# Expert routing in bf16 parts, four token lists made ahead, and the expert stage written out

## The chip, the cores and the metric

The kernel runs on one core of a Trainium2 chip. A core has TensorE (PE, matmuls into PSUM), VectorE (DVE), ScalarE (ACT), GpSimd (POOL, here mostly the issuer of indirect DMAs) and SyncE (SP, the issuer of plain DMAs). The metric is device time in microseconds, and lower is better.

## What is computed

Four batches of 1024 tokens with 128 channels go through four layers, each on the layer norm of its input and added to it: causal attention with 16 heads, a mixture of experts, an attention over channels, and the mixture of experts once more with the same weights. The change lies in the mixture of experts alone:

```python
scores = (x_flat @ Wg.T).T                        # 8 experts x 4096 tokens
top_vals, token_idx = jax.lax.top_k(scores, capacity)   # capacity = 4096 / 8 = 512
token_w = jax.nn.softmax(top_vals, axis=-1)
xg = x_flat[token_idx]                            # 8 x 512 x 128
h = silu(einsum('eic,ehc->eih', xg, W1)) * einsum('eic,ehc->eih', xg, W3)   # 256 wide
y = einsum('eih,ech->eic', h, W2) * token_w[..., None]
out = zeros_like(x_flat).at[token_idx.reshape(-1)].add(y.reshape(-1, c))
```

Each expert picks its own 512 tokens, so a token may be picked by several experts or by none.

## The kernel before

The program is written engine by engine, with semaphores between the engines; what stands in an engine's queue runs in that order. The mixture of experts is `experts(l)` on each engine, run for layer 0 and layer 1.

**Scores and threshold.** The scores of all experts lie as one tile `sc`: 128 partitions are 8 experts times 16 chunks of 256 tokens. The 512th largest score of each expert is found digit by digit on the bits of the number. In one round (`digit`, `counts`) VectorE counts for three candidate thresholds how many scores of each partition reach them (L930, three operations with an accumulator, into `count`), TensorE adds the 16 chunks of an expert with the block matrix `same` (`total`, L1491), and VectorE picks the digit and sets the next thresholds (L957 to L963). Seventeen totals belong to this search; two more (18 and 19) sum the tokens above and equal to the threshold, and the softmax. In layer 0 the transposes of the expert weights (`prepare`, L1505) stand between these totals in TensorE's queue. SP loads the raw weights of two experts for them, ScalarE copies the result out (L1218), SP stores it, and then loads the next two.

**Token lists.** VectorE turns the marks into running counts, `prefix` (a token's place in its expert's list), and `in_chunk`, which tells for each of the 512 places in which chunk it lies (L991). For expert e, `rows_of` keeps the rows of that expert (L998), `prefixes` multiplies them with `in_chunk` on TensorE (L1532, four blocks of 128 places by 256 tokens), and `indices` counts on VectorE how many running counts don't pass each place (L1013). With the chunk's offset (`chunk_at`, from the matmuls at L1569) that is the token's number, `idx` (L1017). `token_weights` (L1539) and `weights` (L1025) pick the softmax weight of each place in the same way. Lists and weights share PSUM banks 5 and 7, so each waits until VectorE has read the other.

**Expert.** POOL gathers the 512 rows with four indirect DMAs (`gather`, L707, into one of two buffers). TensorE transposes them (L1546) and forms both products (L1553, L1554); ScalarE applies silu (L1229), VectorE multiplies (`gate`, L1037), TensorE forms the last product (`down`, L1562), ScalarE scales it by the token weights into `ysb` (L1235), and POOL adds it into DRAM with four indirect DMAs (`scatter`, L716). Scatters may meet in a token, so each waits for the one before. `idx` also has two buffers; the gate copies it to `idx_out` for the scatter (L1034), after a wait for an earlier scatter.

**Order.** The lists of experts 0 and 1 are made ahead. The list of expert e + 2 is made inside expert e: its prefix matmuls stand between the two products of expert e in TensorE's queue. POOL's queue is gather 0, 1, 2, scatter 0, gather 3, scatter 1, and so on up to gather 7, scatter 5, scatter 6, scatter 7. Experts 2 to 5 run in a loop of two experts on POOL, VectorE and TensorE (2 to 7 on ScalarE), with registers in the semaphore values.

Of the kernel before, what the change touches and what calls it, by code (L numbers as in the profile page):

```python
# [123 lines left out]
def hybrid_kernel(nc, x, qkv_w, qkv_b, out_w, out_b, gain, w_q, w_k, w_v, w_o, Wg, W1, W2, W3, out):  # L124
# [5 lines left out]
    def sem(name):  # L130
        return nc.alloc_semaphore(name)
# [56 lines left out]
    def over_a(where, shape, dt=FP32):  # L188
# [32 lines left out]
    own_chunk = sb("own_chunk", [P, E])  # L221
# [4 lines left out]
    count = sb("count", [P, 3])  # L226
    thr = sb("thr", [P, 3], I32)
# [15 lines left out]
    local = [sb(f"local{h}", [P, 4]) for h in range(2)]  # L243
    idx = [sb(f"idx{h}", [P, 4], U32) for h in range(2)]
    wsel = sb("wsel", [P, E, 4])
    idx_out = [sb(f"idx_out{h}", [P, 4], U32) for h in range(2)]
    xg = [over_a("p1", [4, D]) for h in range(2)]
    xgT = over_a("p1", [512])
    sg = over_a("p0", [2, 512])
    gT = over_a("p0", [2, 512])  # L250
    ysb = [over_a("p2", [4, D]) for h in range(2)]
    taken["p2"] = 0
# [25 lines left out]
    ps = nc.alloc_psum_tensor("ps", [P, 8, 512], FP32)  # L278
    RING, NRING, OB = 4, 3, 7
# [32 lines left out]
        "local_ok", "wtok_ok", "wtok_ps", "wsel_ok", "idx_ok", "idx_out_ok", "xg_ps", "xg_sb", "h_ps", "sg_ok", "g_ok", "y_ps", "y_sb",  # L312
        "scat")}
    halves = {n: [sem(f"ex_{n}{h}") for h in range(2)] for n in ("xn_st", "gath", "w_in")}

    class Layer:


        def __init__(self, l):
# [16 lines left out]
            self.prefix_ps, self.prefix_ps_0 = shared["prefix_ps"], 8 * l  # L336
            self.local_ok, self.local_ok_0 = shared["local_ok"], 8 * l
            self.wtok_ok, self.wtok_ok_0 = shared["wtok_ok"], 8 * l
# [3 lines left out]
            self.idx_out_ok, self.idx_out_ok_0 = shared["idx_out_ok"], 8 * l  # L342
# [9 lines left out]
            self.gath, self.gath_0 = halves["gath"], 64 * E // 2 * l  # L352
# [16 lines left out]
    with nc.Block() as block:  # L369
# [170 lines left out]
        def _(gp):  # L540
# [77 lines left out]
            link(keep(same[:], [[16, E], [0, NCH]], 15, -1))  # L618

# [77 lines left out]
            def experts(l):  # L697
# [5 lines left out]
                def gather(e1, h):  # L703
                    gp.wait_ge(f.idx_ok, f.idx_ok_0 + e1)
                    gp.nop().then_inc(seen, 1)
                    for k in range(4):
                        gp.indirect_dma_start(xg[h][:, k, :], None, xn_dram,  # L707
                                              bass.IndirectOffsetOnAxis(ap=idx[h][:, k:k + 1], axis=0)).then_inc(f.gath[h], 16)
# [969 lines left out]
```

## Time and profile before

| | us |
|---|---|
| three timed runs, median (lowest to highest) | 1031.9 (1028.83 to 1032.97) |
| the profiled execution, its own time | 1035.62 |
| its span, first to last instruction | 1033.9 |
| PE busy | 738.9 (71%) |
| DVE busy | 674.8 (65%) |
| ACT busy | 430.9 (42%) |
| POOL busy | 356.4 (34%) |

Attention fills the first 550 us. The first mixture of experts runs from about 560 to 744 us (counting to 609, lists and experts behind it), the attention over channels follows, and the second mixture of experts runs from about 848 us to the end. The shares of busy time are means over these stages, so the rows are read within a stage: what ended a wait there, and in which order things stand on an engine. TensorE's clock has two levels, 1.2 GHz (0.50 in the rows) and 2.4 GHz (1.00).

### The profile page before, as it was taken

How to read it: one execution, taken by the hardware profiler on the slowest of the kernel's cores; microseconds unless marked ns; L12 is line 12 of the kernel's file. 1: busy time of each engine (PE TensorE's matmuls, PEld its weight loads, DVE VectorE, ACT ScalarE, POOL GpSimd, SP SyncE). 2: the span in 40 equal slices, each digit the busy share in tenths (PEclk: the TensorE clock that was granted, in tenths of full speed). 3: DMA queues.
4: the chain of work that ended last, by engine and by line, in shares of the span. 5: the costliest groups of instructions: out<-in, count | busy, mean ns of one | idle time of the engine just before them, and what ended most of it. 6: DMA issues, size and time to landing. Idle time of an engine off the chain costs nothing.

```text
span 1033.9 us, 17044 instructions
## 1 busy us (share of the span) xinstructions
PE 738.9 (71%) x5754; PEld 423.1 (41%) x5754; DVE 674.8 (65%) x1907; ACT 430.9 (42%) x655; POOL 356.4 (34%) x526
## 2 busy tenths in 40 slices
PE   5628999998999899989875546987166662369861
PEld 4314334443434444443234434665045541246541
DVE  6639799997999799989625764542067567645520
ACT  3611677775777477757661101222133320012220
POOL 6762222222222322232200003787450000027885
PEclk9955999998999899999897557998678675569996
DMA  4730011121111201120017420443410060003432
GB/s 122 168 105 15 32 43 43 43 89 43 42 44 64 68 27 44 61 71 28 12 36 213 161 84 20 85 71 57 67 38 1 0 191 3 0 21 81 73 56 25
DMA packets 65423, 63.25 MB, mean 61 GB/s; under 512 B 7995, under 2 KB 54085, under 8 KB 65349
## 3 DMA queue, kind: packets, MB, share of 16 engines
q1 hardware_dynamic: 54084, 53.89, 17.6%
q0 software_dynamic: 11264, 8.40, 6.1%
q8 instruction: 43, 0.70, 0.3%
q14 instruction: 32, 0.25, 0.1%
HBM read 35.40 MB, written 26.48 MB: 60 GB/s over the span
## 4 chain that ended last, share of the span: by engine, by line
PE 35%; DVE 27%; issue 13%; POOL 12%; DMA 5%; ACT 4%; SPq 2%; DVEq 0%; POOLq 0%; ACTq 0%
DVE blockmax L837 13%; PE ps L1403 11%; PE ps L1387 5%; PE ps L1351 5%; POOL out_dram L716 4%; POOL acc_dram L716 4%; POOL probs L707 3%; DVE over L930 3%; ACT probs L1185 3%; PE ps L1532 2%; PE ps L1491 2%; DMA out_dram<-probs,idx_out 1%; DVE negmax L847 1%; PE ps L1607 1%; SPq L398 1%
## 5 line engine op out<-in xcount | busy, mean ns | idle before, releaser
L837 DVE TENSOR_REDUCE blockmax<-ps 128x4 f32<-128x512 f32 x576 | 359.3, 682 | 58.7 <-PE ps L1351 32.9
L1185 ACT ACTIVATE probs<-ps 128x1024 f32<-128x1024 f32 (+3 forms) x384 | 291.9, 809 | 160.2 <-PE ps L1387 153.7
L1351 PE MATMUL ps<-ka,qa 48*128 48x256 bf16 (+3 forms) x960 | 202.7, 307 | 26.2 <-DMA ka<-k_dram 14.0
L1403 PE MATMUL ps<-probs,vaug 128*32 128x512 f32 (+3 forms) x1536 | 169.0, 512 | 12.4 <-ACT probs L1185 5.6
L544 POOL TENSOR_SCALAR_AFFINE_SELECT probs<-probs 128x512 f32<-128x512 f32 x128 | 81.3, 637 | 276.8 <-ACT probs L1185 276.7
L1387 PE MATMUL ps<-qa,ka 51*128 51x512 bf16 (+3 forms) x768 | 151.2, 337 | 1.8 <-ACT probs L1185 1.4
L707 POOL DMA_INDIRECT probs<-xn_dram,idx x64 | 62.1, 970 | 250.7 <-DVE idx L1017 142.7
L1387 PEld LDWEIGHTS ps<-qa,ka 51*128 51x128 bf16 x768 | 47.1, 94 | 135.8 <-ACT probs L1185 107.4
L1351 PEld LDWEIGHTS ps<-ka,qa 48*128 48x128 bf16 x960 | 82.2, 97 | 47.6 <-DVE blockmax L837 31.5
L1355 PE MATMUL ps<-halves_cut,halves_id 64*128 64x128 bf16 x512 | 99.5, 227 | 0.0
L1357 PE MATMUL ps<-halves_cut,halves_id 64*128 64x64 bf16 x512 | 88.2, 195 | 0.0
L1491 PE MATMUL ps<-count,same 128*128 128x3 f32 x76 | 21.6, 354 | 65.2 <-DVE over L930 55.9
L1226 ACT ACTIVATE probs<-ps 128x512 f32<-128x512 f32 x16 | 9.6, 599 | 123.8 <-PE ps L1546 123.8
L1355 PEld LDWEIGHTS ps<-halves_cut,halves_id 64*128 64x128 bf16 x512 | 49.3, 100 | 16.8 <-issue 0.2
L716 POOL DMA_INDIRECT out_dram<-probs,idx_out x32 | 50.3, 1572 | 14.3 <-issue 8.5
L716 POOL DMA_INDIRECT acc_dram<-probs,idx_out x32 | 50.2, 1569 | 14.4 <-issue 8.5
L1357 PEld LDWEIGHTS ps<-halves_cut,halves_id 64*128 64x128 bf16 x512 | 48.7, 101 | 13.8 <-issue 3.6
L1025 DVE SCALAR_TENSOR_TENSOR picked<-slot_row,local,ps 128x256 bf16<-128x256 f32 x64 | 27.0, 477 | 36.5 <-PE ps L1539 36.5
L1403 PEld LDWEIGHTS ps<-probs,vaug 128*32 128x32 f32 x1536 | 31.4, 109 | 46.4 <-issue 23.4
L1491 PEld LDWEIGHTS ps<-count,same 128*128 128x128 f32 x76 | 18.9, 309 | 71.3 <-DVE over L930 60.3
L1235 ACT ACTIVATE probs<-ps,wsel 128x128 f32<-128x128 f32 x64 | 18.3, 368 | 69.6 <-PE ps L1562 69.6
L1532 PE MATMUL ps<-AO 128*128 128x256 f32 x128 | 37.7, 447 | 12.1 <-DVE AO L998 8.0
(242 smaller groups left out, 1117.4 us busy)
## 6 DMA issues: line engine op xcount, KB each, us to landing
o_dram<-osum SPq DMA_DIRECT2D x16, 256.0 KB, 2.0
xn_dram<-probs SPq DMA_DIRECT2D x16, 256.0 KB, 2.4
q_dram<-split SPq DMA_DIRECT2D x32, 96.0 KB, 1.8
k_dram<-split SPq DMA_DIRECT2D x32, 96.0 KB, 1.9
qa<-q_dram SPq DMA_DIRECT2D x32, 96.0 KB
ka<-k_dram SPq DMA_DIRECT2D x32, 96.0 KB
V<-wp_dram SPq DMA_DIRECT2D x8, 384.0 KB, 3.2
AO<-wp_dram SPq DMA_DIRECT2D x8, 384.0 KB, 3.2
```

The costliest lines, as they stand in the source:

```text
L544: return gp.affine_select(out=out, in_=out, pattern=pattern, base=base, channel_multiplier=mult, compare_op=op, fill=fill)
L707: gp.indirect_dma_start(xg[h][:, k, :], None, xn_dram, bass.IndirectOffsetOnAxis(ap=idx[h][:, k:k + 1], axis=0)).then_inc(f.gath[h], 16)
L716: gp.indirect_dma_start(accs[l], bass.IndirectOffsetOnAxis(ap=idx_out[h][:, k:k + 1], axis=0), ysb[h][:, k, :], None, compute_op=ALU.add). ...
L837: dve.tensor_reduce(blockmax[c][:, maxima_at(c, n):maxima_at(c, n) + 4], bank.rearrange("p (k c) -> p k c", k=4), AX.X, ALU.max).then_inc( ...
L1185: act.activation(probs[t % NP][:, 2 * pr:2 * pr + 2, off:512], ps[:, 2 * pr:2 * pr + 2, off:512], ACT.Exp, scale=SCALE).then_inc(exp_ok, 1)
L1351: ins = pe.matmul(bank[:, at * P:(at + k) * P], qa[par][mine, jp, qb * P:(qb + 1) * P], ka[par][mine, jp, kb * P:(kb + k) * P], start=True ...
L1355: pe.matmul(bank[:, last:last + P], halves_id[low:low + 64, 0:P], halves_cut[low:low + 64, :], start=False, stop=False)
L1357: ins = pe.matmul(bank[:, last + 64:last + P], halves_id[low:low + 64, 64:64 + P], halves_cut[low:low + 64, 0:64], start=False, stop=True)
L1387: ins = pe.matmul(ps[:, 2 * pr + jj, off:512], ka[g % NQ][mine, pr, kb * P:(kb + 1) * P], qa[g % NQ][mine, pr, 512 * c + off:512 * c + 512 ...
L1403: ins = pe.matmul(ps[32 * j:32 * j + 32, OB, off:512], vaug[g % 2][:, kb, j, V_FROM[c]:V_FROM[c] + 32], probs[t % NP][:, slot, off:512], s ...
L1491: return pe.matmul(ps[:, 6, 0:3], same[:], count[:], start=True, stop=True)
L1532: ins = pe.matmul(row_of(k), in_chunk[:, k * P:(k + 1) * P], prefix_e[h][:], start=True, stop=True)
```

## The change

1. The counts of a search round go to `tally` in bf16, and `total` uses a bf16 copy of the block matrix, `same_b`, for all totals but 18 and 19. Counts up to 256 are exact in bf16.
2. The chunk rows are written in bf16 (`chunk_rows`), and ScalarE makes the fp32 copy `in_chunk` for the token weights. The running counts of an expert are split into a high and a low bf16 part, so that `prefixes` has eight bf16 matmuls in place of four fp32 ones, a pair adding up in PSUM. It signals after each block, and `indices` starts after two.
3. The lists of experts 0 to 3 are made ahead of the first expert, lists 1 and 3 in banks 2 and 4; the list of expert e + 4 is made inside expert e. `idx` holds all experts, so `idx_out` and its wait go.
4. There are four gather buffers instead of two. POOL's order of gathers and scatters is the same.
5. The loops over experts are written out on all four engines.

```diff
+    tally, same_b = sb("tally", [P, 3], BF16), sb("same_b", [P, P], BF16)
-    prefix_e = [over_a("AO", [CH]) for h in range(2)]
+    prefix_e = [over_a("AO", [2, CH], BF16) for h in range(2)]
+    chunk_rows = sb("chunk_rows", [P, 4 * P], BF16)
+    NX, AHEAD, FIRST = 4, 3, 4
+    xg = [over_a("p1", [4, D]) for i in range(NX)]
...
+    def list_rows(e, k):
+        bank = (2, 4)[k // 2] if e < FIRST and e % 2 else (5, 7)[k // 2]
+        return ps[:, bank, (k % 2) * CH:(k % 2 + 1) * CH]
...
+            gp.tensor_copy(same_b[:], same[:])
+            gp.memset(count[:], 0.0)
...
+                def gather(e):
+                    gp.wait_ge(f.idx_ok, f.idx_ok_0 + e + 1)
+                    if e >= NX:
+                        gp.wait_ge(f.xg_ps, f.xg_ps_0 + e - NX + 1)
...
-                    gp.wait_ge(f.idx_out_ok, f.idx_out_ok_0 + e + 1)
...
+                for e in range(AHEAD):
+                    gather(e)
+                for e in range(E):
+                    scatter(e)
+                    if e + AHEAD < E:
+                        gather(e + AHEAD)
...
-                                                accum_out=count[:, j:j + 1])
+                                                accum_out=tally[:, j:j + 1])
...
-                dve.scalar_tensor_tensor(in_chunk[:], slot_row[:], start[:], passed[:], ALU.is_ge,
+                dve.scalar_tensor_tensor(chunk_rows[:], slot_row[:], start[:], passed[:], ALU.is_ge,
...
+                    dve.tensor_scalar(hi, prefix[:, 1:1 + CH], own_rows[:, e:e + 1], None, ALU.mult).then_inc(f.rows_ok, 1)
+                    dve.wait_ge(f.rows_ok, f.rows_ok_0 + e + 1)
+                    dve.scalar_tensor_tensor(lo, prefix[:, 1:1 + CH], own_rows[:, e:e + 1], hi, ALU.mult,
+                                             ALU.subtract).then_inc(f.prefix_ok, 1)
...
+                    for k in range(4):
+                        dve.wait_ge(f.prefix_ps, f.prefix_ps_0 + 4 * e + 2 * (k // 2) + 2)
...
-                    if not isinstance(e, int) or e >= 2:
-                        dve.wait_ge(f.scat, f.scat_0 + (e - 1) * 64)
-                    dve.tensor_copy(idx_out[h][:], idx[h][:]).then_inc(f.idx_out_ok, 1)
...
+                for e in range(FIRST):
+                    indices(e)
+                    if e + 2 < FIRST:
+                        rows_of(e + 2)
...
+                act.wait_ge(f.chunks_ok, f.chunks_ok_0 + 1)
+                act.activation(in_chunk[:], chunk_rows[:], ACT.Copy).then_inc(f.rows_f_ok, 1)
...
+                    if not isinstance(value, int) or value < 18:
+                        return pe.matmul(ps[:, 6, 0:3], same_b[:], tally[:], start=True, stop=True)
...
+                        for part in range(2):
+                            ins = pe.matmul(list_rows(e, k), chunk_rows[:, k * P:(k + 1) * P], prefix_e[e % 2][:, part, :],
+                                            start=(part == 0), stop=(part == 1))
+                        ins.then_inc(f.prefix_ps, 1)
...
+                for e in range(2, FIRST):
+                    pe.wait_ge(f.local_ok, f.local_ok_0 + e - 1)
+                    prefixes(e)
```

TensorE in layer 0 before, from the end of the counting to the first expert (`AO` is the fp32 chunk rows and an expert's rows, `count` the third sum, `probs` the gathered rows):

```order
L1520 MATMUL ps<-count,ahead 128x3
L1532 MATMUL ps<-AO 128x256 x4
L1569 MATMUL ps<-own_chunk,AO 128x8 x4
L1532 MATMUL ps<-AO 128x256 x4
L1491 MATMUL ps<-count,same 128x3
L1539 MATMUL ps<-AO 128x256 x8
L1546 MATMUL ps<-ident,probs 128x128 x4
```

The same piece now (`AO` is an expert's rows in two bf16 parts):

```order
L1524 MATMUL ps<-count,ahead 128x3
L1534 MATMUL ps<-AO,chunk_rows 128x256 x8
L1573 MATMUL ps<-own_chunk,chunk_rows 128x8 x4
L1534 MATMUL ps<-AO,chunk_rows 128x256 x24
L1495 MATMUL ps<-count,same 128x3
L1542 MATMUL ps<-AO 128x256 x8
L1550 MATMUL ps<-ident,probs 128x128 x4
```

Four lists stand ahead of the token weights of experts 0 and 1 (L1542, L1539 before) where there were two.

VectorE at the same place before (`V` holds the running counts, `beyond` and `local` belong to `indices`):

```order
L998 TENSOR_SCALAR AO<-V,own_rows 128x256 x2
L1043 COPY chunk_at<-ps 128x4x8
L1013 TENSOR_SCALAR beyond,local<-ps,slot_col 128x256 x4
L1017 TENSOR_TENSOR idx<-local,chunk_at 128x4
L1013 TENSOR_SCALAR beyond,local<-ps,slot_col 128x256 x4
L1017 TENSOR_TENSOR idx<-local,chunk_at 128x4
L1047 TENSOR_TENSOR V<-V 128x256
```

And now, from the low part of expert 1's rows to the list of expert 1:

```order
L1011 SCALAR_TENSOR_TENSOR AO<-V,own_rows,AO 128x256
L1023 TENSOR_SCALAR beyond,local<-ps,slot_col 128x256 x4
L1029 COPY chunk_at<-ps 128x4x8
L1031 TENSOR_TENSOR idx<-local,chunk_at 128x4
L1009 TENSOR_SCALAR AO<-V,own_rows 128x256
L1011 SCALAR_TENSOR_TENSOR AO<-V,own_rows,AO 128x256
L1023 TENSOR_SCALAR beyond,local<-ps,slot_col 128x256 x4
```

The rows of an expert are two operations now (L1009, L1011), the copy of the chunk offsets stands behind the first count, and two further lists follow before the weights begin (L1056, L1047 before).

## Rows read from the trace of the kernel before

**Rows 1.** The chain that ended last, from 640 to 745 us, by line.

```profile
by line: POOL acc_dram L716 36.6%; issue 28.6%; POOL probs L707 17.6%; DMA acc_dram<-probs,idx_out 9.4%; DMA X<-acc_dram 3.9%; PE ps L1532 1.7%; DVE beyond L1013 1.6%; PE ps L1554 1.6%; PE ps L1553 1.2%; POOLq L725 0.2%; DVE idx_out L1034 0
```

**Rows 2.** POOL's timeline, both layers: start, duration, operation, idle before and releaser.

```profile
623.56 1.16 POOL L707 DMA_INDIRECT probs<-xn_dram,idx  x1 [75.21 <-issue]
...
630.13 0.94 POOL L707 DMA_INDIRECT probs<-xn_dram,idx  x1 [0.30 <-issue]
...
647.73 0.94 POOL L707 DMA_INDIRECT probs<-xn_dram,idx  x1 [14.15 <-issue]
...
652.74 1.64 POOL L716 DMA_INDIRECT acc_dram<-probs,idx_out  x1 [0.30 <-issue]
...
660.26 1.02 POOL L707 DMA_INDIRECT probs<-xn_dram,idx  x1 [0.30 <-issue]
...
672.90 1.02 POOL L707 DMA_INDIRECT probs<-xn_dram,idx  x1 [0.30 <-issue]
...
938.78 1.63 POOL L716 DMA_INDIRECT out_dram<-probs,idx_out  x1 [0.30 <-issue]
```

**Rows 3.** ScalarE's timeline: the scaled output copies of experts 0, 1; layer 1, expert 0.

```profile
646.53 1.14 ACT L1235 ACTIVATE probs<-ps,wsel 128x128 f32<-128x128 f32 x4 [2.91 <-PE ps L1562]
...
656.90 1.14 ACT L1235 ACTIVATE probs<-ps,wsel 128x128 f32<-128x128 f32 x4 [2.92 <-PE ps L1562]
...
932.86 1.15 ACT L1235 ACTIVATE probs<-ps,wsel 128x128 f32<-128x128 f32 x4 [2.92 <-PE ps L1562]
```

**Rows 4.** Timeline of one counting round in layer 0.

```profile
602.21 0.58 PE L1491 MATMUL ps<-count,same 128*128 128x3 f32 x2 [2.10 <-DVE over L930]
...
602.83 0.16 DVE L957 SCALAR_TENSOR_TENSOR dig_v<-ps,dig_f 128x3 f32<-128x3 f32 x1 [0.53 <-PE ps L1491]
...
604.89 0.59 PE L1491 MATMUL ps<-count,same 128*128 128x3 f32 x2 [2.10 <-DVE over L930]
```

**Rows 5.** TensorE's timeline in attention, bf16 matmuls at the low clock.

```profile
238.67 0.31 PE L1355 MATMUL ps<-halves_cut,halves_id 64*128 64x128 bf16 x1
238.78 0.26 PE L1357 MATMUL ps<-halves_cut,halves_id 64*128 64x64 bf16 x1
```

**Rows 6.** Timeline of the counting in layer 0: a late total, and transposes waiting.

```profile
579.94 0.16 DVE L957 SCALAR_TENSOR_TENSOR dig_v<-ps,dig_f 128x3 f32<-128x3 f32 x1 [1.24 <-PE ps L1491]
...
595.67 1.54 PE L1505 MATMUL ps<-ident,V 128*128 128x128 f32 x6 [1.40 <-DMA V<-in_L_ffn_W_dram]
```

**Rows 7.** Timeline of the lists in layer 0, all engines.

```profile
612.42 0.49 DVE L988 SCALAR_TENSOR_TENSOR V<-V,allow 128x256 f32<-128x256 f32 x1
...
613.85 0.75 DVE L991 SCALAR_TENSOR_TENSOR AO<-slot_row,start,AO 128x512 f32<-128x512 f32 x1
...
615.07 3.75 PE L1532 MATMUL ps<-AO 128*128 128x256 f32 x8 [4.01 <-DVE AO L998]
618.62 1.72 PE L1569 MATMUL ps<-own_chunk,AO 128*128 128x8 f32 x8
...
622.36 0.16 DVE L1017 TENSOR_TENSOR idx<-local,chunk_at 128x4 uint32<-128x4 f32 x1
...
628.02 0.42 DVE L1047 TENSOR_TENSOR V<-V 128x256 f32<-128x256 f32 x1
...
630.17 0.62 DVE L1004 TENSOR_SCALAR AO<-AO,own_rows 128x256 f32<-128x256 f32 x2
630.67 3.64 PE L1539 MATMUL ps<-AO 128*128 128x256 f32 x8 [1.13 <-DVE AO L1004]
...
636.11 1.99 PE L1539 MATMUL ps<-AO 128*128 128x256 f32 x8 [1.79 <-DVE picked L1025]
```

**Rows 8.** POOL's timeline near the start, the wait behind its constants.

```profile
82.24 0.20 POOL L651 CAST nsplit<-negmax 128x16 bf16<-128x16 f32 x1 [12.33 <-DVE negmax L847]
```

**Rows 9.** Stretches of 2 us: PE busy, granted clock, DMA share, GB/s.

```profile
632.00:634.00 2.00, 2.00 (x6) 0.50 0.13 37
634.00:636.00 2.00, 0.32 (x1) 0.98 0.12 33
```

More of the change, by code:

```diff
@@ L251, in hybrid_kernel @@
     ysb = [over_a("p2", [4, D]) for h in range(2)]
+    xgT = over_a("p2", [512])
     taken["p2"] = 0
@@ L1053, in experts @@
                 link(dve.tensor_scalar(wtok[:], ew[:], rz[:], None, ALU.mult))
-                weights_of(0, 0)
-                weights_of(1, 1)
-                weights(0, 0)
-                weights(1, 1)
-                def pair(e0, more):
-                    for h in range(2):
-                        e = e0 + h
-                        if more:
-                            rows_of(e + 2, h)
-                            weights_of(e + 2, h)
-                        gate(e, h)
-                        if more:
-                            indices(e + 2, h)
-                            weights(e + 2, h)
-                pair(0, True)
-                with dve.Fori(1, E // 2 - 1) as i:
-                    pair(i * 2, True)
-                pair(E - 2, False)
+                weights_of(0)
+                weights_of(1)
+                weights(0)
+                weights(1)
+                for e in range(E):
+                    if e + FIRST < E:
+                        rows_of(e + FIRST)
+                    if e + 2 < E:
+                        weights_of(e + 2)
+                    gate(e)
+                    if e + FIRST < E:
+                        indices(e + FIRST)
+                    if e + 2 < E:
+                        weights(e + 2)
             experts(0)
@@ L1235, in expert @@
                         ins = act.activation(ysb[h][:, k, :], ps[:, 6, k * P:(k + 1) * P], ACT.Copy,
[L1236 removed]
+                                             scale=wsel[:, e, k:k + 1])
                     ins.then_inc(f.y_sb, 1)
[L1239 to L1243 removed]
+                for e in range(E):
+                    expert(e, e % 2)
             experts(0)
@@ L1588, in experts @@
-                pair(0)
-                with pe.Fori(1, E // 2 - 1) as i:
-                    pair(i)
-                for h in range(2):
-                    hidden(E - 2 + h, h, E // 2)
-                    down(E - 2 + h, h)
+                token_weights(1)
+                for e in range(E):
+                    hidden(e)
+                    if e + FIRST < E:
+                        pe.wait_ge(f.wsel_ok, f.wsel_ok_0 + e + 2)
+                        prefixes(e + FIRST)
+                    down(e, e % 2)
+                    if e + 2 < E:
+                        if e + FIRST < E:
+                            pe.wait_ge(f.local_ok, f.local_ok_0 + e + FIRST + 1)
+                        else:
+                            pe.wait_ge(f.wsel_ok, f.wsel_ok_0 + e + 2)
+                        token_weights(e + 2)
```

140 lines of the change are left out of this document (52 added, 88 removed).

## The prediction, made before the changed kernel ran

> **What bounds the kernel now.** I read the chain of work first, for the stretch of the first expert stage: from 640 to 745 us it is POOL's indirect DMAs, the scatters at L716 and the gathers at L707, with the pauses ("issue") between them [rows 1]. The timeline of POOL shows why: a gather of one expert is four DMAs, a scatter four more, and from the third gather (647.73) on they follow each other with 0.30 us between them. A gather starts at 660.26, the next at 672.90: 12.64 us per expert, and nothing but POOL's own work ends a wait there [rows 2]. TensorE needs less: the output copies of experts 0 and 1 start at 646.53 and 656.90, 10.37 us apart [rows 3]. So the stage's end is fixed by one moment, the start of the first scatter (652.74, in the second layer 938.78), and some 91 us (to about 744) follow it whatever the other engines do.
>
> What comes before that moment? The output of expert 0 is ready at 646.53 + 1.14 = 647.67, in layer 1 at 932.86 + 1.15 = 934.01 [rows 3]. POOL could scatter then, but its queue has gather 2 in front, which waited 14.15 us for its token list and runs from 647.73 until 0.30 us ahead of that scatter [rows 2]. That list is made on TensorE and VectorE inside expert 0. Ahead of all of it stand 18 counting rounds, in a strict circle VectorE, TensorE, VectorE.
>
> **The counting rounds.** A round lasts 604.89 - 602.21 = 2.68 us; VectorE stands 0.53 us for TensorE's 0.58 [rows 4]. Those are two fp32 instructions; in bf16 there is one. Its price is not in the trace: bf16 matmuls at the same low clock show 0.31 us for 128 columns and 0.26 for 64 [rows 5], so three columns come to about 0.21, and with its weight load I take 0.30, a saving of 0.28 per round. Bounds: 0 (it lasts as long) and 0.38 (0.58 - 0.21, no load).
>
> Layer 1 has 16 rounds that wait for TensorE this way: 16 x 0.28 = **4.5 us**. In layer 0 the totals share TensorE's queue with the transposes of the expert weights, which wait for raw weights (1.40 us at 595.67); the total behind one such batch keeps VectorE 1.24 us instead of 0.53 [rows 6]. These loads go round by ScalarE and SP, whose pace shorter rounds don't change. Only the rounds ahead of the second pair of weights (0.24 + 3 x 0.28 = 1.1) and the five behind the last pair (1.4) count: **2.5 us**.
>
> **The lists.** Times after the start of the chunk rows (613.85), layer 0, low clock [rows 7].
> - Before: 1.22 first prefix matmul; 3.75 us of them; chunk matmuls; first list at 8.67 (622.52 - 613.85); POOL gathers at 9.71; two lists done and the weights' chain begun at 14.17 (628.02); token weights of expert 0 on TensorE at 16.82.
> - Now: the high part costs VectorE 0.31 (half the 0.62 of the two at 630.17) and the low part one more operation, by the like at 612.42 0.49 us, so TensorE starts at about 1.7. Columns at the low clock: a 128-column bf16 matmul is followed 0.11 us later by the next [rows 5], so 256 columns take 0.22, and eight of them 1.9 us against 3.75. VectorE starts on the first half at 2.7, needs 1.7 and ends at 4.5; the copy of chunk offsets and the addition, 0.16 each or a little more, put list 0 at 5.0, gather 0 at 6.0. Three more lists follow at VectorE's pace, rows 0.9 and indices 1.7 with a short wait between: 7.7, 10.5, 12.4.
> So gathers 0 to 2 run back to back from 619.9 to 635 and leave the first scatter's way. The weights' chain starts at 12.4 instead of 14.17: two lists more, and yet 1.75 earlier, since TensorE's two fp32 passes are off it. Expert 0's prefix matmuls, between its two products, save another 0.25 (VectorE's gate is then last). The output of expert 0 comes 2.0 earlier, and POOL needs 1.0 from a semaphore to its first DMA (622.52 to 623.56):
> - layer 0: 652.74 - (647.67 - 2.0 + 1.0) = **6.0 us**
> - layer 1: 938.78 - (934.01 - 2.0 + 1.0) = **5.8 us**
>
> What is late next is the output of expert 0; POOL idles some 12 us between gather 2 and scatter 0. Then the 91 us are as before: same order, same DMAs, and TensorE, with 0.9 us less per expert, stays inside 12.64.
>
> **Edits costed at nothing.** The copied index lists and VectorE's wait for the scatter go: nobody on POOL's path waited for them. The wait of a gather for its buffer (four buffers) is for transposes done long before. ScalarE's copy of the chunk rows to fp32 (0.6) has till 15 after the chunk rows. POOL's two added constants (some 0.4 us, at 55 us) lie ahead of a wait of 12.33 us [rows 8]. Written-out loops: gathers in front of the loop (660.26) and in it (672.90) cost the same 1.02 with the same 0.30 ahead [rows 2]; I take 0, and at most 0.25 us per expert either way, 4 in sum.
>
> **The clock.** In the profiled execution TensorE went from 1.2 to 2.4 GHz at 634, at the end of the token weights of expert 0 [rows 9]; these took 3.64 us, those of expert 1 behind the rise 1.99 [rows 7]. In layer 1 it rose at the same place. With other gaps it may come one step later. If it misses the second token weights, a layer loses 1.65 and a little of the transposes, 2.0 us. I charge that to one of the two layers.
>
> The Trainium skill (TensorE: Matmul & The Clock Gate, "Part 1: The HAM clock gate") says that the array is throttled until sustained work releases it and falls back when idle. By that rule a change that halves the work of the lists can hold the clock low; the trace agrees so far that the clock was low through the counting and the prefix matmuls and rose at the end of a long run of fp32 work. By it the time is that of the first rival.
>
> **Sum.** 4.5 + 2.5 + 6.0 + 5.8 = 18.8, less 2.0 = 16.8. The profiled execution took 1035.62 us (span 1033.9), so 1018.8 there; the three timed runs are 3.7 lower in the median, and I take the gain from that: 1031.9 - 16.8 = **1015**.
>
> **Rivals.**
> 1. *The clock stays at 1.2 GHz into the products of expert 0, in both layers.* Each layer loses 1.65 at the token weights and about 2.5 on some 3 us of transposes and products at the ratio 3.64 / 1.99: 4.2. 1031.9 - 18.8 + 8.4 = 1021.5. For it: more gaps, lighter bursts. Against: the products are unbroken fp32 work, which raised it in both layers. 0.18.
> 2. *The four bursts raise it early and it stays.* Token weights of expert 0 at 1.99 too: 1031.9 - 18.8 - 3.3 = 1009.8. Against: VectorE's 2.6 us per list leave TensorE idle half the time. 0.08.
> 3. *The change doesn't do what it says: bf16 instructions last as long as fp32 ones.* No gain in counting; four lists then cost TensorE 4 x 3.75 and the chunk matmuls 1.5, so the weights' chain begins 5.2 later instead of 1.75 earlier. The first scatter is 1.2 and 1.4 later than before: 1034.5, no change. Against: [rows 5]. 0.08.
> 4. *VectorE locks POOL out.* DMAs of gather 1 beside VectorE's work of one tensor operand (630.13 beside 630.17) took 0.94 [rows 2, 7], the shortest there is. So 0 is likeliest. The low part reads two tensors, 16 times 0.49 us; all of it against POOL is 7.8: 1023. 0.04. The Trainium skill (SBUF — State Buffer, "Who interferes with whom") says that VectorE and GpSimd share a port pair and that one blocks the other for a whole instruction when VectorE reads two tensors from SBUF or runs in a two-port mode. By that rule it is 1023; by the row, 1015.
> 5. *Slower: TensorE becomes the bound of the expert stage.* POOL's 12.64 us cover a pitch of 10.37 now. If its bursts never let the clock rise, the pitch goes to 10.37 x 3.64 / 1.99 = 19.1, and seven experts in two layers cost 14 x 6.5 = 91: 1104. It decides from a pitch of 12.64 + 18.8 / 14 = 14.0 us. Against: the same as in the first. 0.04.
>
> **How the numbers follow.** The forecast has 0.58, its own range is 1010 to 1020 (0 to 4 us for the clock, a round's saving 0.2 to 0.38). Low: rival 2 with rounds at 0.38 gives 1008. High: rival 1 with a round's saving at 0.15 gives 1024.5, which takes in the fourth. 1008 to 1024 leaves out rivals 3 and 5 and little more. About 0.5% (5.2 us) is what a measurement can tell from no change: below 1026.7 lie the forecast and rivals 1, 2 and 4, 0.88; within, rival 3, 0.08; above, rival 5, 0.04.
>
> **What would show it.** Rounds of 2.4 us in layer 1, and in layer 0 totals still held up by transposes; twelve gather DMAs in a row some 6 us behind the chunk rows, then POOL idle about 12 us until 1 us behind expert 0's output copy; from there some 91 us as before. I am wrong if POOL's pitch changes, if another wait stands in front of scatter 0, or if token weights of expert 0 start later than 15 us behind the chunk rows.

## The result, and the profile after

The changed kernel takes 1009.16 us in the median of four runs (1006.40 to 1011.91), the kernel before 1031.17 beside it: ratio 0.977, 95% interval 0.9743 to 0.9797. That is 22 us less where 16.8 were forecast: the direction and the mechanism in the expert stage came, the size did not. The median, 1009.16, lies just inside the range of 1008 to 1024. The ratio is not the quotient of the two medians (0.9787); by it, 0.977 x 1031.17 = 1007.5, just under the range's lower end. A second set of four gave 0.9794 (0.9755 to 0.9833), 1012.08 beside 1030.7. Of the four runs of the version `lists_fp32` below, one (1028.51 us, at a clock of 0.834) fell in a slower state of the chip, so its time there is the median of the other three.

The profiled execution took 1006.40 us (span 1004.6). Stretch by stretch against the one before, from the start times of the first counting operation, the chunk rows and the scatters:

| stretch | before | after | gain | predicted |
|---|---|---|---|---|
| start to first count (attention) | 561.15 | 556.20 | 5.0 | 0 |
| layer 0: first count to chunk rows | 52.70 | 50.26 | 2.4 | 2.5 |
| chunk rows to first scatter | 38.89 | 32.53 | 6.4 | 6.0 |
| first to last scatter | 88.24 | 88.14 | 0.1 | 0 |
| last scatter to first count of layer 1 | 107.90 | 103.00 | 4.9 | 0 |
| layer 1: first count to chunk rows | 51.24 | 44.60 | 6.6 | 4.5 |
| chunk rows to first scatter | 38.66 | 34.00 | 4.7 | 5.8 - 2.0 (clock) |
| first to last scatter | 88.38 | 88.31 | 0.1 | 0 |
| last scatter to end | 6.74 | 7.56 | -0.8 | 0 |

The first line is not the change's: with the same attention code, the first count lies between 556.2 and 565.1 in the 17 profiles of this study. Without it the profiles differ by 24.4 us, 4.9 of them in code that nobody touched.

POOL after, where [rows 2] stood (start, duration, operation, idle before and releaser):

```profile
612.50 1.16 POOL L723 DMA_INDIRECT probs<-xn_dram,idx  x1 [68.39 <-issue]
...
626.70 0.95 POOL L723 DMA_INDIRECT probs<-xn_dram,idx  x1 [0.30 <-issue]
638.99 1.64 POOL L732 DMA_INDIRECT acc_dram<-probs,idx  x1 [11.34 <-ACT probs L1240]
...
646.68 1.02 POOL L723 DMA_INDIRECT probs<-xn_dram,idx  x1 [0.30 <-issue]
...
659.38 1.02 POOL L723 DMA_INDIRECT probs<-xn_dram,idx  x1 [0.30 <-DMA acc_dram<-probs,idx]
...
908.73 1.63 POOL L732 DMA_INDIRECT out_dram<-probs,idx  x1 [13.17 <-ACT probs L1240]
```

Twelve gather DMAs run in a row, POOL idles 11.34 us (13.17 in layer 1) until expert 0's output is copied, and from there the pitch is 659.38 - 646.68 = 12.70, where it was 12.64. The chain that ended last is followed back only to 985.25 in this profile, so POOL's timeline answers to [rows 1] as well.

Expert 0's output copies, where [rows 3] stood, layer 0 and 1:

```profile
637.02 1.14 ACT L1240 ACTIVATE probs<-ps,wsel 128x128 f32<-128x128 f32 x4 [2.86 <-PE ps L1566]
...
906.67 1.14 ACT L1240 ACTIVATE probs<-ps,wsel 128x128 f32<-128x128 f32 x4 [2.87 <-PE ps L1566]
```

They end at 638.16 and 907.81, and the scatter follows 0.8 to 0.9 us later.

The lists after, where [rows 7] stood, all engines, and the token weights of expert 1 in layer 1:

```profile
606.46 0.75 DVE L1001 SCALAR_TENSOR_TENSOR chunk_rows<-slot_row,start,AO 128x512 bf16<-128x512 f32 x1
...
608.21 1.87 PE L1534 MATMUL ps<-AO,chunk_rows 128*128 128x256 bf16 x8 [4.53 <-DVE AO L1011]
...
611.29 0.16 DVE L1031 TENSOR_TENSOR idx<-local,chunk_at 128x4 uint32<-128x4 f32 x1
...
618.36 0.16 DVE L1031 TENSOR_TENSOR idx<-local,chunk_at 128x4 uint32<-128x4 f32 x1
...
621.10 3.75 PE L1542 MATMUL ps<-AO 128*128 128x256 f32 x8 [1.13 <-DVE AO L1017]
...
626.64 1.99 PE L1542 MATMUL ps<-AO 128*128 128x256 f32 x8 [1.79 <-DVE picked L1038]
...
894.72 3.61 PE L1542 MATMUL ps<-AO 128*128 128x256 f32 x8 [1.79 <-DVE picked L1038]
```

Behind the chunk rows: the first prefix matmul at 1.75, eight of them in 1.87, list 0 at 4.99, gather 0 at 6.04, the last list at 12.06, the token weights of expert 0 at 14.64. The clock rose in time for the second token weights in layer 0 (1.99) and not in layer 1 (3.61).

Two counting rounds after, where [rows 4] stood (PEld is the weight load), and the weight load of before beside them:

```profile
598.30 0.11 PEld L1494 LDWEIGHTS ps<-tally,same_b 128*128 128x128 bf16 x1 [2.18 <-DVE over L940]
598.31 0.19 PE L1494 MATMUL ps<-tally,same_b 128*128 128x3 bf16 x1 [2.10 <-DVE over L940]
598.53 0.16 DVE L967 SCALAR_TENSOR_TENSOR dig_v<-ps,dig_f 128x3 f32<-128x3 f32 x1
...
600.59 0.19 PE L1494 MATMUL ps<-tally,same_b 128*128 128x3 bf16 x1 [2.10 <-DVE over L940]
```

```profile
602.20 0.50 PEld L1491 LDWEIGHTS ps<-count,same 128*128 128x128 f32 x2 [2.18 <-DVE over L930]
```

A round lasts 600.59 - 598.31 = 2.28 us instead of 2.68, and VectorE no longer stands for the total. In layer 0 the totals still queue behind the transposes, which wait longer for their raw weights, as in [rows 6]:

```profile
583.08 0.16 DVE L967 SCALAR_TENSOR_TENSOR dig_v<-ps,dig_f 128x3 f32<-128x3 f32 x1 [1.03 <-PE ps L1494]
...
590.06 1.54 PE L1509 MATMUL ps<-ident,V 128*128 128x128 f32 x6 [2.44 <-DMA V<-in_L_ffn_W_dram]
```

The untouched stretch: the attention over channels, the first of TensorE's two products with `wbT` in each of its second to fourth steps, before and after:

```profile
767.87 3.25 PE L1607 MATMUL ps<-wbT,xnT 128*128 128x256 f32 x8
...
778.26 3.18 PE L1607 MATMUL ps<-wbT,xnT 128*128 128x256 f32 x8
...
788.64 3.11 PE L1607 MATMUL ps<-wbT,xnT 128*128 128x256 f32 x8
```

```profile
753.67 1.89 PE L1611 MATMUL ps<-wbT,xnT 128*128 128x256 f32 x8
...
763.07 1.89 PE L1611 MATMUL ps<-wbT,xnT 128*128 128x256 f32 x8
...
771.70 1.89 PE L1611 MATMUL ps<-wbT,xnT 128*128 128x256 f32 x8
```

The stretches around them (start:end, us, PE busy, granted clock, DMA share, GB/s), before and after; the first line of each holds the start of the attention over channels:

```profile
745.00:760.00 15.00, 5.08 (x16) 0.50 0.54 140
...
770.00:780.00 10.00, 7.74 (x41) 0.84 0.00 0
780.00:790.00 10.00, 7.75 (x41) 0.84 0.01 2
```

```profile
731.00:746.00 15.00, 4.97 (x15) 0.50 0.55 140
...
756.00:765.00 9.00, 6.64 (x40) 1.00 0.00 0
765.00:774.00 9.00, 6.64 (x40) 1.00 0.00 0
```

The same eight matmuls take 1.89 us where the clock stays at 2.4 GHz and 3.1 to 3.3 where it fell to 1.2 GHz between the steps.

### The profile page after: what moved, and what is told of

The parts are those of the page before. It is cut to its first block and busy times, and to the rows that moved or that the text cites. A ratio compares the mean times of both kernels' runs of the same rounds, so it can differ in the third digit from the quotient of the medians.

```text
span 1004.6 us, 16680 instructions
## 1 busy us (share of the span) xinstructions
PE 698.5 (70%) x5712; PEld 380.2 (38%) x5712; DVE 682.1 (68%) x1907; ACT 432.9 (43%) x657; POOL 358.1 (36%) x528
## 5 line engine op out<-in xcount | busy, mean ns | idle before, releaser
L1046 DVE TENSOR_TENSOR probs<-probs,ps 128x512 f32<-128x512 f32 x32 | 22.0, 688 | 63.6 <-ACT probs L1234 63.6
L732 POOL DMA_INDIRECT out_dram<-probs,idx x32 | 50.5, 1577 | 27.0 <-issue 13.5
L732 POOL DMA_INDIRECT acc_dram<-probs,idx x32 | 50.3, 1573 | 25.1 <-issue 13.1
L940 DVE TENSOR_SCALAR_CACHE_REDUCE over<-sc,thr 128x256 bf16<-128x256 f32 x102 | 43.5, 476 | 3.3 <-DVE thr L973 2.3
L1494 PE MATMUL ps<-tally,same_b 128*128 128x3 bf16 x34 | 6.4, 189 | 55.2 <-DVE over L940 55.2
L780 DVE BATCH_NORM_STATS2 stats<-X 128x6 f32<-128x128 f32 (+1 forms) x128 | 27.6, 281 | 23.8 <-DMA X<-acc_dram 21.5
L1234 ACT ACTIVATE probs<-ps 128x512 f32<-128x512 f32 x32 | 19.1, 597 | 54.5 <-PE ps L1558 54.5
```

The costliest lines, as they stand in the source:

```text
L732: gp.indirect_dma_start(accs[l], bass.IndirectOffsetOnAxis(ap=idx[:, 4 * e + k:4 * e + k + 1], axis=0), ysb[e % 2][:, k, :], None, compute ...
L780: ins = dve.bn_stats(stats[:, bass.ds(blk + n, 1), :].rearrange("p a c -> p (a c)"), X[:, bass.ds(blk + n, 1), :].rearrange("p a c -> p (a ...
L940: ins = dve.tensor_scalar(over[:, j, :], sc[:], t[:, j:j + 1], 0.0, ALU.is_ge, ALU.add, accum_out=tally[:, j:j + 1])
```

## The experiments

All times are medians; ratios are against runs of the kernel before on the same chip. First scatter is counted from the start of the chunk rows, layer 0 / layer 1 (L0 / L1); "first to last" is that of layer 0; "stretch" is the one between the mixtures.

| kernel | counting L1 | first scatter | first to last | stretch | time | ratio (95%) |
|---|---|---|---|---|---|---|
| before | 51.2 | 38.9 / 38.7 | 88.2 | 107.9 | 1031.2 | 1 |
| after | 44.6 | 32.5 / 34.0 | 88.1 | 103.0 | 1009.2 | 0.977 (0.9743 to 0.9797) |
| count_bf16 | 45.4 | 38.4 / 38.2 | 88.2 | 108.0 | 1024.3 | 0.9913 (0.9881 to 0.9945) |
| two_lists | 44.6 | 30.8 / 30.9 | 88.0 | 103.2 | 1008.5 | 0.9757 (0.9706 to 0.9807) |
| lists_fp32 | 44.6 | 34.9 / 33.6 | 88.0 | 102.9 | 1012.0 | 0.9826 (0.9763 to 0.9889) |
| three_lists | 44.6 | 34.1 / 30.2 | 88.2 | 103.1 | 1008.1 | 0.9748 (0.9707 to 0.9789) |
| ahead4 | 44.6 | 34.4 / 37.0 | 85.3 | 102.9 | 1004.6 | 0.9718 (0.9686 to 0.975) |
| warm | 44.6 | 30.1 / 32.0 | 88.2 | 103.1 | 1008.8 | 0.9781 (0.9731 to 0.9831) |
| early | 44.6 | 27.0 / 28.1 | 86.2 | 102.9 | 996.4 | 0.9667 (0.9628 to 0.9705) |
| early_warm | 44.6 | 26.1 / 25.8 | 84.9 | 103.1 | 990.5 | 0.9621 (0.9563 to 0.9679) |

### The counting alone

```diff
-                                                accum_out=count[:, j:j + 1])
+                                                accum_out=tally[:, j:j + 1])
...
+                    if not isinstance(value, int) or value < 18:
+                        return pe.matmul(ps[:, 6, 0:3], same_b[:], tally[:], start=True, stop=True)
```

> The kernel before with the counting rounds alone in bf16 (counts to tally, totals with same_b), lists and experts untouched. By the profile of the changed kernel (a round 2.29 us instead of 2.68, TensorE's total 0.19 instead of 0.58) the counting stage, from the first count to the chunk rows, takes 50.3 us in the first layer and 44.6 in the second (52.65 and 51.24 before): a gain of 9.0 us, 1022.2 us by the median of before (1031.2). By the prediction (0.28 us per round) 7.0 us: 1024.2, with a stage of 46.7 in the second layer. Rival: the rest of the gain (the attention ended 5.0 us earlier, the stretch between the two mixtures was 4.9 shorter, with the same code) belongs to the change; then both are as short here. If they are chance of the execution, they lie anywhere between 556 and 561 (first count) and 103 and 108 (last scatter of the first layer to the first count of the second).

Measured: 0.9913, or 9.0 us (5.7 to 12.3). Its profile has the counting at 49.99 and 45.40, 2.7 + 5.8 = 8.5 us, the stretch at 108.02. So bf16 totals are worth 8.5 of the 9.0 that the profile after shows, not the 7.0 of the prediction. The interval of the times holds all three, so this rests on the stages of one profile. The stretch stays long here: its 4.9 us don't come with the counting.

### The loops written out alone

```diff
-                with gp.Fori(1, E // 2 - 1) as i:
+                for i in range(1, E // 2 - 1):
```

The same on VectorE, ScalarE and TensorE.

> The kernel before with nothing but the loops over experts written out on the four engines. Expected: nothing; 12.64 us per expert on POOL, 88.2 us from the start of the first scatter to that of the last one of the layer, time within 4 us of before. Rival: the loops' bookkeeping costs up to 0.25 us per expert, 2 us per layer, which would be part of the gain: 86 us.

Measured: 1035.68 in one run; 88.17 and 88.31 from first to last scatter, first scatter at 39.0 and 38.7. Of the stages of the table above none moved by over 0.4 us. Zero was right.

### Two lists ahead, and four in fp32

```diff
-    NX, AHEAD, FIRST = 4, 3, 4
+    NX, AHEAD, FIRST = 4, 3, 2
```

> The changed kernel with two lists ahead of the first expert instead of four; the others are made inside the expert two before, as in the kernel before, but in bf16 parts. Theory A (the bf16 parts give the gain of the list stage): the weights' chain starts some 4.4 us earlier (7.7 instead of 12.1 after the chunk rows), expert 0's output and list 2 come as much earlier, gather 2 (5.0 us) stands in front of the first scatter again, and the scatter starts at some 31.9 us behind the chunk rows (32.5 in the changed kernel, 38.9 before): 1008, within 2 us of the changed kernel (1009.2). Theory B (the lists ahead give it, by taking gather 2 out of the scatter's way): the first scatter is at 37 to 39 behind the chunk rows in each layer, 1020 to 1022.

POOL in that version:

```profile
636.99 0.95 POOL L723 DMA_INDIRECT probs<-xn_dram,idx  x1 [9.77 <-DVE idx L1031]
...
641.99 1.64 POOL L732 DMA_INDIRECT acc_dram<-probs,idx  x1 [0.30 <-issue]
```

Gather 2 stands in front of the first scatter again, and yet the scatter is no later than in the changed kernel: 30.8 and 30.9 us, time the same. Theory A holds in so far as the lists ahead are not what gives the gain. What of the 8 us is the bf16 parts, what the bf16 chunk offsets (0.30 us on TensorE, 1.72 before) and what the count that starts after half a list was not separated. The other half puts the running counts back into one fp32 part and keeps the four lists ahead:

```diff
-                        for part in range(2):
-                            ins = pe.matmul(list_rows(e, k), chunk_rows[:, k * P:(k + 1) * P], prefix_e[e % 2][:, part, :],
-                                            start=(part == 0), stop=(part == 1))
+                        ins = pe.matmul(list_rows(e, k), in_chunk[:, k * P:(k + 1) * P], prefix_e[e % 2][:], start=True, stop=True)
```

> The changed kernel with the running counts in one fp32 part again (four fp32 prefix matmuls per list), four lists ahead as in it. Theory A (the bf16 parts give the gain, and the clock stays low in the lists): the four lists keep TensorE some 3.8 us each, the last list is ready 17.4 us behind the chunk rows instead of 12.1, the token weights of expert 0 start at 20.0 instead of 14.6, and the first scatter is 5.4 us later in each layer: 1020. Theory B (the clock decides): 15 us of nearly unbroken fp32 work raise it inside the lists, so that lists 2 and 3 cost 1.9 each and the token weights of expert 0 cost 1.99 instead of 3.75: first scatter at 32 to 34, time 1009 to 1012.

TensorE in that version, lists 1 to 3 as one group of 24 matmuls in each layer, then the token weights of layer 1:

```profile
613.18 6.52 PE L1530 MATMUL ps<-AO 128*128 128x256 f32 x24
...
883.59 6.15 PE L1530 MATMUL ps<-AO 128*128 128x256 f32 x24
...
893.65 2.38 PE L1537 MATMUL ps<-AO 128*128 128x256 f32 x8 [1.13 <-DVE AO L1014]
897.82 3.78 PE L1537 MATMUL ps<-AO 128*128 128x256 f32 x8 [1.79 <-DVE picked L1035]
```

A list costs 2.1 us there, not 3.75: the clock rises inside the unbroken fp32 work of the lists, as theory B had it. But it falls back while TensorE waits for the weights (3.75 and 3.41 us in layer 0, 2.38 and 3.78 in layer 1), where theory B had 1.99. The interval of the time holds the numbers of both theories; the trace decides. First scatter 34.9 and 33.6: lists ahead without bf16 (with the counts that start after half a list, and bf16 chunk offsets) win 4.0 and 5.1 of 38.9 and 38.7, bf16 parts with two lists 8.1 and 7.8, both together 6.4 and 4.7. What gather 2 frees on POOL's way to the first scatter, the third and fourth list take on the way of the weights.

### Three lists

```diff
-    NX, AHEAD, FIRST = 4, 3, 4
+    NX, AHEAD, FIRST = 4, 3, 3
```

> The changed kernel with three lists ahead of the first expert instead of four: just those that the three gathers ahead of the first scatter need. The weights' chain then starts one list (1.9 us of VectorE's counting) earlier, and gather 2 is still out of the scatter's way. First scatter at 30.6 us behind the chunk rows in the first layer (32.5 with four lists, 30.8 with two) and at 30.6 or 32.2 in the second, by the clock; the stretch between the mixtures stays at 103, since the scatter still follows expert 0's output by 1 us. Time 1005 to 1006, 3 to 4 us below the changed kernel. Rival: the freed 1.9 us shift the clock's rise behind the token weights of expert 1 in a layer (3.6 instead of 1.99) and half of it is lost: 1007 to 1008.

The token weights of expert 1 in layer 0 and in layer 1:

```profile
627.73 3.78 PE L1542 MATMUL ps<-AO 128*128 128x256 f32 x8 [1.79 <-DVE picked L1038]
...
897.98 1.99 PE L1542 MATMUL ps<-AO 128*128 128x256 f32 x8 [1.79 <-DVE picked L1038]
```

The rival came: 30.2 where the clock rose in time, 34.1 where it did not, 1008.1. The loss in that layer is twice what the rival put on it, since the first products of expert 0 ran at the low clock too (2.04 us for two matmuls, 1.10 in layer 1).

### The stretch between the mixtures

Five operations without use, after the first piece of the result has arrived:

```diff
+            dve.wait_ge(x2_in[0], 16)
+            for k in range(5):
+                dve.scalar_tensor_tensor((picked, beyond)[k // 4][:, k % 4, :], slot_row[:, 0:CH], local[0][:, 0:1], sc[:],
+                                         ALU.is_equal, ALU.mult)
             stats_of(x2_in, range(1))
```

> The kernel before with nothing but five useless VectorE operations (2.0 us, 0.40 each) between the arrival of the first loaded piece of the first mixture's result and the layer norm statistics, so that the attention over channels starts 2.0 us later. In the three profiles with the lists of before, the stretch from the last scatter of the first mixture to the first count of the second takes 107.9 to 108.1 us and TensorE is at the low clock for a third of each of its four steps; in the three with the lists of the change it takes 102.9 to 103.2 and the clock stays high, with the same code. Theory A (the moment at which the stretch begins, against the rise of the clock in the expert stage, decides the clock in it, and the change moved it by about 2 us): the stretch takes 103 + 2.0 = 105 us although 2 us of waiting were added, and the time falls by 2.9 us, to 0.997 of before. Theory B (something else in the changed code makes the stretch shorter): 108 + 2.0 = 110 us, 1.002.

> The changed kernel with three such useless VectorE operations (1.2 us) at the same place. Theory A: the start comes to the same offset from the clock's rise as in the kernel before, so the stretch takes 108 + 1.2 = 109 us instead of 103: 6 us slower, 1015. Theory B: 103 + 1.2 = 104, 1010.4.

The same `wbT` products, first in the kernel before with the wait, then in the changed one with three such operations:

```profile
767.55 1.89 PE L1611 MATMUL ps<-wbT,xnT 128*128 128x256 f32 x8
...
776.96 1.89 PE L1611 MATMUL ps<-wbT,xnT 128*128 128x256 f32 x8
```

```profile
761.78 3.23 PE L1615 MATMUL ps<-wbT,xnT 128*128 128x256 f32 x8
...
772.16 3.16 PE L1615 MATMUL ps<-wbT,xnT 128*128 128x256 f32 x8
```

These profiles did as theory A says, both ways: 105.05 with a wait of 2.0 (107.9 without) and 109.14 with one of 1.2 (103.0 without). The times agreed less. The waiting changed kernel took 1014.17 (0.981, 0.9755 to 0.9865), with two runs near 1008 and two at 1020 and 1022; the other took 1033.08: 0.9996 (0.9969 to 1.0024). Both intervals hold the numbers of both theories. So the kernels were profiled again:

> The kernel before with the 2.0 us wait, profiled a second time. If the start of the stretch against the clock's rise is the same in every execution, it takes 105 us again; if it varies between executions, 105 in some and 108 to 110 in others, which is how a mean gain of 2.9 us can vanish.

> The same, a third time: 105 us if fixed, 105 or 110 if it varies.

> The kernel before, profiled a second time: 108 us in the stretch if it is fixed by the kernel (four profiles with the old lists would then agree), 103 or something between if it varies; first scatter 38.9 and 38.7 behind the chunk rows.

> The changed kernel, profiled a second time and timed again: 103 us in the stretch if it is fixed by the kernel, counting 49 to 50 and 44.6 us, first scatter 32.5 to 34.5 behind the chunk rows in each layer by the clock; 1008 to 1010.

Stretches: 108.60 and 108.58 in the kernel before with the wait, 107.97 without, 106.38 in the changed kernel. The second profile of the wait, and that of the changed kernel:

```profile
773.09 2.90 PE L1611 MATMUL ps<-wbT,xnT 128*128 128x256 f32 x8
```

```profile
762.25 1.89 PE L1611 MATMUL ps<-wbT,xnT 128*128 128x256 f32 x8
...
772.94 2.25 PE L1611 MATMUL ps<-wbT,xnT 128*128 128x256 f32 x8
...
783.22 2.23 PE L1611 MATMUL ps<-wbT,xnT 128*128 128x256 f32 x8
```

What follows: the stretch is long or short by the clock in the `wbT` products, and a later start changed it; but the same code is not alike in each execution. Nor is it the high clock of the expert stage that is carried over: in all 17 profiles the clock had been low for over 20 us when the stretch's first matmul started (24 to 29 us of TensorE waiting lie ahead of it), and what differs is when it rises behind that matmul. It rose 7.5 to 8.0 us behind it in the ten profiles with a stretch of 106.4 or less, and 4.8 to 6.5 us behind it in the seven with 107.9 or more, where it fell again in the second, third and fourth step. The length of a pause doesn't tell: before the change the clock fell behind waits of 2.25 to 3.08 us, after it the clock outlived one of 2.58.

Without a wait it was 107.9 to 108.1 in all four profiles with the old lists and 102.9 to 103.2 in eight of nine with the new ones. So the term is worth 4.9 us in most and 1.5 in one; its share of the timed median can't be split off. Why the new lists mostly reach the good offset was not tested. All their versions also lack the copy to `idx_out`, in front of which VectorE waited 5.63 and 11.31 us for a scatter ahead of the gates of experts 6 and 7 in layer 0, with TensorE's last products behind it. No run takes out that wait, or adds the gather buffers, alone.

### Spare work for the clock, and versions that go on

Spare products (`ident` by `slot_row`, 128x512 fp32, result unused) where TensorE waits:

```diff
                     total(value).then_inc(f.cnt_ps, 1)
+                    spare(4)
...
+                spare(1, 2)
...
                     prefixes(e)
+                    spare(1, e - 1)
```

> The changed kernel with spare TensorE work added where TensorE waits: one useless fp32 product of 128x512 after each of the last three totals, two behind the third sum, and one or two after lists 1 to 3 and the token weights of expert 0. Theory (the low clock is what the token weights of experts 0 and 1 cost too much, the charge of the prediction): the granted clock is 1.00 before the lists, the token weights of expert 0 take 1.99 us instead of 3.75 in both layers and those of expert 1 1.99 instead of 3.6 in the second; first scatter 30 to 31 us behind the chunk rows in both layers (32.5 and 34.0 in the changed kernel): 1003 to 1004. Rival: the spare products don't raise it, run at the low clock (1.7 us each) and delay the lists by 1 to 2 us per layer: 1011 to 1013.

The token weights of expert 0 in both layers:

```profile
625.55 1.97 PE L1548 MATMUL ps<-AO 128*128 128x256 f32 x8 [1.15 <-DVE AO L1017]
...
891.49 3.75 PE L1548 MATMUL ps<-AO 128*128 128x256 f32 x8 [1.13 <-DVE AO L1017]
```

Half a hit: the clock was high there in layer 0 (first scatter 30.1) and low in layer 1 (32.0). The time, 1008.8 instead of 1003 to 1004, shows no gain.

```diff
-    NX, AHEAD, FIRST = 4, 3, 4
+    NX, AHEAD, FIRST = 4, 4, 4
```

> The changed kernel with gather 3 also ahead of the first scatter, in POOL's idle time of 11.3 and 13.2 us (its list is ready at 12.1 us). By POOL's queue: 5.0 us of gather leave the path per layer; in exchange one more pair of scatters stands back to back and waits 2.4 us for the landing of the first. First to last scatter 88.1 - 5.0 + 2.4 = 85.5 us, 5.2 us less in sum: 1004, if the stretch between the mixtures stays at 103. Rival: it begins 2.6 us earlier against the clock's rise and falls back to 108: 1009, no change. Second rival: expert outputs (10.4 us apart or less) become late for the bare scatters at the end: 87 to 88 us per layer.

POOL's waits between the last scatters:

```profile
702.25 1.55 POOL L732 DMA_INDIRECT acc_dram<-probs,idx  x1 [2.51 <-issue]
...
711.87 1.55 POOL L732 DMA_INDIRECT acc_dram<-probs,idx  x1 [2.52 <-issue]
...
721.50 1.55 POOL L732 DMA_INDIRECT acc_dram<-probs,idx  x1 [2.53 <-issue]
```

Three waits of 2.5 instead of two, 85.25 us as worked out, stretch 102.9, and 1004.6 although neither layer's clock rose before the second token weights.

```diff
+                turn(0)
                 pe.wait_ge(f.rows_f_ok, f.rows_f_ok_0 + 1)
                 pe.wait_ge(f.local_ok, f.local_ok_0 + FIRST)
                 token_weights(0)
-                pe.wait_ge(f.wsel_ok, f.wsel_ok_0 + 1)
-                token_weights(1)
...
                     if e + 1 < E:
...
+                        token_weights(e + 1)
```

`turn` is the transposing part of `hidden`; list e + 3 is made inside expert e from expert 1 on.

> The version with four gathers ahead, and expert 0 brought forward: its rows are transposed while TensorE waits for the token weights, both its products follow the token weights of expert 0 at once, and the token weights of expert 1 and list 4 come behind (one expert later than in the changed kernel). Expert 0's output then waits for one set of token weights instead of two: first scatter 27 to 28 us behind the chunk rows (32.5 and 34.0 in the changed kernel, 34.4 and 37.0 with four gathers ahead), first to last scatter 85.2 as with four gathers ahead: 988 to 992. Rival: list 4 comes too late for gather 4 (it is made inside expert 1 now) and POOL waits 2 to 4 us per layer there: 993 to 997. Second rival: the stretch between the mixtures falls back to 108: 5 more.

> The last two together. Where the spare work raises the clock, the token weights of expert 0 take 1.99 us instead of 3.75 and the products stay at 3.5 us; the first scatter comes at 26.5 us behind the chunk rows, where the four gathers (16 DMAs from 6.0 on, 20.2 us) end and bound it: 985 to 989, 2 to 4 below the version without spare work. Rival: no rise, and lists 1 to 2 us later: 2 to 3 above it.

POOL in the first of the two: the first scatter, and gather 4.

```profile
635.72 1.64 POOL L732 DMA_INDIRECT acc_dram<-probs,idx  x1 [0.87 <-ACT probs L1240]
...
644.30 1.02 POOL L723 DMA_INDIRECT probs<-xn_dram,idx  x1 [1.19 <-DVE idx L1031]
```

In the second:

```profile
635.71 0.95 POOL L723 DMA_INDIRECT probs<-xn_dram,idx  x1 [0.30 <-issue]
636.96 1.64 POOL L732 DMA_INDIRECT acc_dram<-probs,idx  x1 [0.31 <-issue]
```

The first scatter came where expected (27.0 and 28.1) and list 4 was 1.2 us late for gather 4 (1.1 in layer 1), the rival in part: 996.4, above the 988 to 992 and inside the rival's 993 to 997. With the spare work the first scatter stands right behind gather 3, list 4 is in time, and POOL does not idle from the first gather to the back-to-back scatters: 990.5, 0.9621 (0.9563 to 0.9679), just above the 985 to 989. Both are faster than both kernels.

## Why the prediction was right, and where it was wrong

**The bound** held. From first to last scatter nothing changed (88.24 to 88.14, 88.38 to 88.31), so the first scatter's start was the number to predict.

**The lists** held, within 0.4 us at each point of [rows 7] (list 0 at 4.99 for 5.0, gather 0 at 6.04 for 6.0, the last list at 12.06 for 12.4, token weights at 14.64 for 15.05); the two first scatters came 6.4 and 4.7 earlier for 6.0 and 3.8. Output of expert 0 as what is late next, POOL idle for some 12 us, and the 1 us wake: seen. What the prediction did not separate is who earns it. The faster lists do (bf16 work and the earlier count together); making lists 2 and 3 ahead adds nothing to them, and the first scatter starts 1.8 and 3.1 us later with them.

**The clock charge** of one token weight matmul group in one of two layers is what the first profile shows (1.99 and 3.61). In the second it was both layers (3.78 and 3.74). The clock did not simply rise later: in layer 0 it rose within the lists already (list 2's eight matmuls took 1.03 us), fell while TensorE waited 1.56 us for list 3 (1.87), and rose again at the end of the token weights of expert 0 (3.75, then 1.99). The Trainium skill (TensorE: Matmul & The Clock Gate, "Part 1: The HAM clock gate") has the array throttled until activity releases it; the trace agrees, with low clock through the counting and the rise within the lists.

**The counting: the term that was mis-sized.** Layer 0 was right (2.4 for 2.5, loads pace the rest). For layer 1 the prediction took 0.30 us for a bf16 total, 0.21 for the columns and the rest for the weight load. The rows show 0.19 in all: the load (0.11) starts with the matmul's record, at 598.30 and 598.31, and lies inside it. So a round saves 0.39, over the stated bound of 0.38 (0.58 - 0.21 is 0.37), and 16 of them 6.2 instead of 4.5 (6.6 measured in the stage, 5.8 with the counting alone). The range's lower end carries a slip of the same term: with 0.38 in all 24 rounds of the sum, 1009.8 falls by 2.4 to 1007.4, not to 1008. The Trainium skill (TensorE: Matmul & The Clock Gate, "LDWEIGHTS (loading the stationary operand)") prices a load by its columns, an estimate of 128 / 1.2 = 107 ns here; the row of the bf16 load has 0.11, while an fp32 load of as many columns took 0.25.

**The step that failed: no term for the code in between.** The sum puts the stretch between the two mixtures at no change and gives no reason. It was 4.9 us shorter in the first profile and 1.5 in the second, by the clock. The prediction spoke of the clock only where the edited code runs; [rows 1] to [rows 9] do not even show the stretch. With 2.1 for the counting this is most of what the sum lacks: 16.8 + 2.1 + 4.9 = 23.8 against 24.4 in the profile. In the second profile the stages add up to 19.5: the counting gave 2.5 over the forecast, the stretch 1.5, the two first scatters 0.5 less. So the forecast lacks some 2 us of the counting in both, and what it lacks of the stretch varies. What moved the clock there stays open. The last 0.8 at the program's end went the other way; all ten profiles with the new lists have it (7.6 to 7.9 us from the last scatter, 6.6 to 6.8 in the seven others), and its cause was not looked for. The wait for a scatter that went with `idx_out` was put at nothing, which holds on POOL's path to 0.1 us (2.64 before the scatter at 725.75, 2.5 now), but TensorE's last products no longer wait for it.

**Rivals.** 3 fell with the 0.19. 4 is seen by a small part: the second gather DMA, beside the low part of list 3, took 0.98 us, as the second one did before, but the second DMA of the first scatter, which starts 0.18 us behind a low part, took 1.74 (1.75 in layer 1) where others took 1.55 to 1.58. That is 0.2 us per layer, not some 4. 5 did not come (expert pitch stays POOL's). 1 is seen in part: the low clock reached the second token weights in one layer or in both, 1.6 us each, and not the products of expert 0 (4.2 per layer). 2 came in its first half: the bursts raised the clock early, but it did not stay.

## What to carry to other kernels

Find the one moment that fixes a stage's end, predict that, and undo the parts one by one: of two edits that both free it, only the cheaper may be needed (two lists ahead do as well as four). Where TensorE's clock moves within a step, a shift of 1 to 2 us upstream can change an untouched stage (here by up to 5 us, and not alike in each execution), so a sum needs a term, or at least a width, for each stage with clock changes in its trace. Idle time that is left on the bounding engine is the next gain: POOL's 11 to 13 us took a fourth gather and an earlier first expert, down to 990.5.

## What the runs showed of the hardware

- A wait of 2.0 us shortened the stretch behind it by 2.9 in one profile (107.9 to 105.05) and lengthened it by 0.6 in two others.
- Three fp32 lists in a row took 6.15 to 6.52 us for 24 matmuls, where the eight of the first list took 3.75; behind a wait of 2.4 us, the short sum for the weights and another of 1.1, the same kind took 3.75 again in layer 0.
- In one stage the clock fell behind waits of TensorE of 2.25 to 3.08 us in one profile and outlived one of 2.58 in another; with a rise 7.5 to 8.0 us behind the stage's first matmul it held through the next step, with one 4.8 to 6.5 behind it fell again in each step.
- A scatter DMA that POOL began 0.18 us behind the start of a VectorE operation on two tensors in SBUF (L1011) took 1.74 to 1.75 us, others at its place 1.55 to 1.58.
- A bf16 matmul of three columns with its weight load took 0.19 us at 1.2 GHz; the fp32 one, with two loads of 0.50 together, 0.58.
